# State products in four 64x64 parts of the TensorE array, with attention, gate and y laid out by batch parity, and all loops written out

### What does this kernel compute?

```python
xn = layer_norm(x) * ln_gamma + ln_beta
Q, K, V = xn @ WQ.T + bQ, xn @ WK.T + bK, xn @ WV.T + bV      # each: batch, token, 16 heads, 64
gate = silu(xn @ Wg.T + bg)
alpha = sigmoid(alpha_logit)                                 # head, 64 state rows
def step(h, qkv):                                            # token by token; h: batch, head, 64, 64
    q, k, v = qkv
    h = alpha[None, :, :, None] * h + k[:, :, :, None] * v[:, :, None, :]
    return h, einsum('bhi,bhij->bhj', q, h)
o = scan(step, zeros, (Q, K, V)) * gate
x = layernorm(x + o.reshape(batch, seq, 1024) @ WO.T + bO + x)
# second layer: shared gated MLP + the best 2 of 8 experts, weighted, added to x; layernorm
shared = (silu(x @ sw1) * (x @ sw2)) @ sw3
w, idx = top_k(softmax(x @ rw + rb), 2)                      # w divided by its sum
routed = sum over the two experts of w * (silu(x @ ew1[e]) * (x @ ew2[e])) @ ew3[e]
x = layernorm(x + shared + routed)
```

### Which lines change?

The state is stored as 64 columns for each batch, the two heads' blocks one above the other. The product of state and query is made for each batch and head in a 64x64 part of the array: rows by head h, columns by batch parity r. `ps_o`, the gate and `og` are laid out accordingly: partitions 64r to 64r+63 hold batches of parity r, and the two heads stand side by side, `ps_o` with one PSUM bank for each head. Attention times v keeps its 128x64 parts, with the columns now chosen by r; the gate projection is four matmuls of 128x64 instead of one of 128x128; y is eight matmuls of 64x128 in two row halves, each half into a bank of its own, instead of four of 128x128. `ps_t` and `ps_s` go, since `ps_o` and `ps_y` now take two banks each: transposes, logits and ranks use `ps_qg`, and the key-value product uses `ps_kv`, with waits to match, and comes after attention times v. VectorE does the gating ahead of the state update, which is one instruction of 128x256 instead of two of 64x256. Every hardware loop on every engine is written out. The weights wo and bg are loaded in four pieces each.

```diff
-        wo_sb = sb("wo_sb", [P, NP, P])
+        wo_sb = sb("wo_sb", [P, NP, 2, P])
...
-        state_of = [sb(f"state{half}", [P, NP, NB, P]) for half in range(HALVES)]
+        state_of = [sb(f"state{half}", [P, NP, NB, DH]) for half in range(HALVES)]
...
-        ps_t, ps_s, ps_o, ps_y = (ps(n, [P, NB, P]) for n in ("ps_t", "ps_s", "ps_o", "ps_y"))
+        ps_o, ps_y = (ps(n, [P, 2, NB, P]) for n in ("ps_o", "ps_y"))
+        qg_rows = ps_qg[:].rearrange("p (b t) -> p b t", b=NB)
+        kv_flat = ps_kv[:].rearrange("p b t -> p (b t)")
+        xnT_by = xnT[:].rearrange("p (i r) t -> p r i t", r=2)
...
             def project_q(n, p):
                 pe.wait_ge(gate_done, n)
+                pe.wait_ge(kbar_done, n)
                 pe.matmul(ps_qg[:], wq_sb[:, p, :], flat(xnT), start=True, stop=True).then_inc(q_ready, 1)
 
-            def project_kgv(n, p):
+            def project_kgv(n, p, states):
                 pe.wait_ge(v_done, n)
+                pe.wait_ge(state_done, states)
                 pe.matmul(flat(ps_kv), wk_sb[:, p, :], flat(xnT), start=True, stop=True).then_inc(k_ready, 1)
                 pe.wait_ge(q_done, n + 1)
-                pe.matmul(ps_qg[:], wg_sb[:, p, :], flat(xnT), start=True, stop=True).then_inc(g_ready, 1)
+                for h in range(2):
+                    for r in range(2):
+                        last = pe.matmul(ps_qg[DH * r:DH * r + DH, 2 * P * h:2 * P * h + 2 * P], wg_sb[:, p, DH * h:DH * h + DH],
+                                         xnT_by[:, r], start=True, stop=True, skip_group_check=True)
+                last.then_inc(g_ready, 1)
...
             def scores(n, u):
 
+                pe.wait_ge(kd_done, n + 1)
+                pe.wait_ge(gate_done, n + 1)
+                for b in range(NB):
+                    last = pe.transpose(qg_rows[:, b, :], kd[:, u, b, :], ident[:])
+                last.then_inc(kT_ready, 1)
                 pe.wait_ge(a_masked, 2 * n + 2)
                 pe.wait_ge(qd_done, n + 1)
-                pe.wait_ge(kd_done, n + 1)
-                for b in range(NB):
-                    last = pe.transpose(ps_t[:, b, :], kd[:, u, b, :], ident[:])
-                last.then_inc(kT_ready, 1)
...
-                for b in range(NB):
-                    pe.matmul(ps_o[:, b, :], state[:, p, b, :], qd[0][:, u, b, :], start=(b == 0), stop=False,
-                              skip_group_check=True)
+                for i in range(NB // 2):
+                    for r in range(2):
+                        for h in range(2):
+                            rows = slice(DH * h, DH * h + DH)
+                            pe.matmul(ps_o[DH * r:DH * r + DH, h, i, :], state[rows, p, 2 * i + r, :], qd[0][rows, u, 2 * i + r, :],
+                                      start=(i == 0), stop=False, skip_group_check=True)
+
+                pe.wait_ge(v_done, n + 1)
+                pe.wait_ge(a_masked, 2 * n + 4)
+                for i in range(NB // 2):
+                    for h in range(2):
+                        for r in range(2):
+                            last = pe.matmul(ps_o[DH * r:DH * r + DH, h, i, :], v_sb[:, u, 2 * i + r, DH * h:DH * h + DH],
+                                             att[:, h, 2 * i + r, :], start=False, stop=(i == NB // 2 - 1), skip_group_check=True)
+                last.then_inc(o_ready, 1)
 
                 pe.wait_ge(kbar_done, n + 1)
-                pe.wait_ge(v_done, n + 1)
+                pe.wait_ge(v_done, n + 1 + (p < NP - 1))
                 for b in range(NB):
                     for h in range(2):
                         own = slice(DH * h, DH * h + DH)
-                        last = pe.matmul(ps_s[own, b, 0:DH], kbar[:, u, b, own], v_sb[:, u, b, own], start=True, stop=True,
-                                         skip_group_check=True)
+                        last = pe.matmul(kv_flat[own, DH * b:DH * b + DH], kbar[:, u, b, own], v_sb[:, u, b, own],
+                                         start=True, stop=True, skip_group_check=True)
                 last.then_inc(kv_ready, 1)
-
-                pe.wait_ge(a_masked, 2 * n + 4)
-                for b in range(NB):
-                    for h in range(2):
-                        last = pe.matmul(ps_o[DH * h:DH * h + DH, b, :], v_sb[:, u, b, DH * h:DH * h + DH],
-                                         att[:, h, b, :],
-                                         start=False, stop=(b == NB - 1), skip_group_check=True)
-                last.then_inc(o_ready, 1)
...
-                for b in range(NB):
-                    last = pe.matmul(ps_y[:, b, :], og[:, u, b, :], wo_sb[:, p, :], start=(p == 0 and b == 0),
-                                     stop=(p == NP - 1 and b == NB - 1), skip_group_check=True)
+                for h in range(2):
+                    for i in range(NB // 2):
+                        for r in range(2):
+                            rows = slice(DH * r, DH * r + DH)
+                            last = pe.matmul(ps_y[:, r, i, :], og[rows, u, 2 * h + i, :], wo_sb[rows, p, h, :],
+                                             start=(p == 0 and h == 0 and i == 0),
+                                             stop=(p == NP - 1 and h == 1 and i == NB // 2 - 1), skip_group_check=True)
...
             for half in range(HALVES):
-                with pe.Fori(half * CH + (half == 0), half * CH + CH) as g:
+                for g in range(half * CH + (half == 0), half * CH + CH):
                     group(half, g)
...
-                act.activation(flat(gate[:, u]), ps_qg[:], ACT.Silu, bias=bg_sb[:, p:p + 1]).then_inc(gate_done, 1)
+                for h in range(2):
+                    last = act.activation(flat(gate[:, u, 2 * h:2 * h + 2]), ps_qg[:, 2 * P * h:2 * P * h + 2 * P], ACT.Silu,
+                                          bias=bg_sb[:, h, p:p + 1])
+                last.then_inc(gate_done, 1)
...
-                        for h in range(2):
-                            rows = slice(DH * h, DH * h + DH)
-                            s = state[rows, p, :, rows]
-                            last = dve.scalar_tensor_tensor(s, s, pw[rows, 7, 0, p:p + 1], ps_s[rows, :, 0:DH], ALU.mult, ALU.add)
-                        last.then_inc(state_done, 1)
+                        s = state[:, p].rearrange("p b j -> p (b j)")
+                        dve.scalar_tensor_tensor(s, s, pw[:, 7, 0, p:p + 1], kv_flat[:, 0:NB * DH], ALU.mult, ALU.add)\
+                           .then_inc(state_done, 1)
...
-                        next_state()
+                        gated()
...
-                        gated()
+                        next_state()
```

More of the change, by code:

```diff
@@ L71, in attention_and_experts @@
         wq_sb, wk_sb, wv_sb, wg_sb = (sb(n, [P, NP, P]) for n in ("wq_sb", "wk_sb", "wv_sb", "wg_sb"))
-        wo_sb = sb("wo_sb", [P, NP, P])
-        bq_sb, bk_sb, bg_sb = (sb(n, [P, NP]) for n in ("bq_sb", "bk_sb", "bg_sb"))
+        wo_sb = sb("wo_sb", [P, NP, 2, P])
+        bq_sb, bk_sb = (sb(n, [P, NP]) for n in ("bq_sb", "bk_sb"))
+        bg_sb = sb("bg_sb", [P, 2, NP])
         bv_sb = sb("bv_sb", [P, NP, P])
@@ L170, in attention_and_experts, with flat @@
         x_parts, z_parts = sem("x_parts"), sem("z_parts")
-        small = [(gamma_sb, gamma), (beta_sb, beta), (bq_sb, bq), (bk_sb, bk), (bg_sb, bg)]
-        loads = [(wg_sb, wg), (wv_sb, wv), (wo_sb, wo), (rw_sb, rw)]
+        def flat(t):
+            return t[:] if len(t.shape) == 2 else t[:].rearrange("p a b -> p (a b)") if len(t.shape) == 3 \
+                else t[:].rearrange("p a b c -> p (a b c)")
+        halves = [(slice(DH * r, DH * r + DH), h, slice(DH * h, DH * h + DH)) for h in range(2) for r in range(2)]
+        small = [(flat(gamma_sb), gamma), (flat(beta_sb), beta), (flat(bq_sb), bq), (flat(bk_sb), bk)]
+        small += [(bg_sb[rows, h, :], bg[own, :]) for rows, h, own in halves]
+        loads = [(flat(wg_sb), wg), (flat(wv_sb), wv)]
+        loads += [(wo_sb[rows, :, h, :], wo[own, :].rearrange("p (n d) -> p n d", n=NP)) for rows, h, own in halves]
+        loads += [(flat(rw_sb), rw)]
         experts = [(s1_sb, s1), (s2_sb, s2), (s3_sb, s3), (up_sb, e_up), (down_sb, e_down)]
@@ L176, in attention_and_experts @@
         ALL_CONSTS = 16 * (len(loads) + len(biases))
-        def flat(t):
-            return t[:] if len(t.shape) == 2 else t[:].rearrange("p a b -> p (a b)") if len(t.shape) == 3 \
-                else t[:].rearrange("p a b c -> p (a b c)")
         phase = ctx.enter_context(ExitStack())
@@ L190, in _ @@
             for dst, src in small:
-                sp.dma_start(flat(dst), src).then_inc(small_loaded, 16)
+                sp.dma_start(dst, src).then_inc(small_loaded, 16)
             for dst, src in biases:
@@ L212, in _ @@
             group(0)
-            with sp.Fori(1, G - 1) as g:
+            for g in range(1, G - 1):
                 group(g)
@@ L237, in x_transposes @@
                 for b in range(NB):
```

(72 more changed lines are left out.)

### Where does the old version spend its time?

One profiled execution on the slowest core, in us unless ns is written; L12 is line 12 of the kernel. 1 busy time (PEld: TensorE's weight loads), 2 busy tenths in 40 slices (PEclk: granted clock), 3 DMA queues, 4 the chain that ended last, 5 costly groups with the idle time before them and its releaser, 6 DMA issues. The chain is left out here.

```text
span 1729.0 us, 49254 instructions
## 1 busy us (share of the span) xinstructions
PE 1560.9 (90%) x18603; PEld 1094.6 (63%) x18604; DVE 964.9 (56%) x2432; ACT 407.9 (24%) x903; POOL 866.1 (50%) x1051
## 2 busy tenths in 40 slices
PE   5999999998999899999999999999945989898886
PEld 3777666676767677676767676676732555555453
DVE  6566555565656465666656566565652333333487
ACT  1121112121212212121212212122212444443211
POOL 5445454545555455546556454555451444444455
PEclk9999999999999999999999999999976999999998
DMA  4000000000000100000010000000021222222343
GB/s 177 2 20 12 24 15 20 15 20 15 20 30 10 28 12 23 15 20 15 22 31 10 26 11 24 14 20 15 20 79 44 63 65 63 62 65 60 102 165 136
DMA packets 58000, 68.70 MB, mean 40 GB/s; under 512 B 10176, under 2 KB 42306, under 8 KB 57568
## 3 DMA queue, kind: packets, MB, share of 16 engines
q1 hardware_dynamic: 48480, 46.16, 8.9%
q0 software_dynamic: 8480, 17.13, 3.1%
q10 hardware_dynamic: 864, 2.63, 0.4%
HBM read 37.74 MB, written 28.66 MB: 38 GB/s over the span
## 5 line engine op out<-in xcount | busy, mean ns | idle before, releaser
L486 POOL TENSOR_TENSOR qd<-q_sb,q_decay 128x512 f32<-128x512 f32 (+3 forms) x516 | 429.8, 863 | 448.5 <-ACT q_sb L419 442.1
L419 ACT ACTIVATE q_sb<-ps_qg,bq_sb 128x512 f32<-128x512 f32 x129 | 88.6, 687 | 709.8 <-PE ps_qg L243 709.8
L1019 POOL DMA_INDIRECT y_dram<-ye,xs x136 | 133.6, 982 | 179.7 <-DVE ye L1008 133.6
L772 DVE TENSOR_TENSOR att<-ps_a,mask 128x512 int32<-128x512 int32 x256 | 164.7, 685 | 58.7 <-PE ps_a L269 58.7
L252 PEld LDWEIGHTS ps_kv<-wv_sb,xnT 128*128 128x128 f32 x1032 | 125.5, 191 | 88.3 <-DVE kd L601 87.8
L783 DVE SCALAR_TENSOR_TENSOR state<-state,pw,ps_s 64x256 f32<-64x256 f32 x256 | 122.5, 478 | 104.4 <-PE ps_s L287 102.6
L613 DVE TENSOR_TENSOR v_sb<-ps_kv,bv_sb 128x512 f32<-128x512 f32 x129 | 89.0, 690 | 143.6 <-PE ps_kv L252 143.6
L539 POOL DMA_INDIRECT xs_dram<-erows,slot x128 | 126.0, 984 | 69.0 <-issue 34.8
L243 PE MATMUL ps_qg<-xnT,wq_sb 128*128 128x512 f32 x258 | 154.6, 683 | 1.0 <-issue 1.0
L269 PE MATMUL ps_a<-qd,kd 64*32 64x96 f32 (+3 forms) x8192 | 146.4, 243 | 8.1 <-issue 8.1
L601 DVE SCALAR_TENSOR_TENSOR kd<-ps_kv,bk_sb,k_decay 128x512 f32<-128x512 f32 x129 | 96.6, 749 | 93.6 <-PE ps_kv L247 93.1
(11 more groups left out here) (178 smaller groups left out, 2192.8 us busy)
## 6 DMA issues: line engine op xcount, KB each, us to landing
xs<-xs_dram SPq DMA_DIRECT2D x144, 66.0 KB, 1.8
state<-y_dram SPq DMA_DIRECT2D x16, 512.0 KB, 3.7
x_in<-x SPq DMA_DIRECT2D x17, 256.0 KB, 3.2
x_res<-x SPq DMA_DIRECT2D x16, 256.0 KB, 2.8
x_dram<-erows SPq DMA_DIRECT2D x16, 256.0 KB, 2.6
kbar<-x_dram SPq DMA_DIRECT2D x16, 256.0 KB, 3.9
out<-v_sb SPq DMA_DIRECT2D x16, 256.0 KB, 2.1
xs_dram<-pad SPq DMA_DIRECT2D x39, 66.0 KB, 1.9
```

The source lines that it names most:

```text
L486: last = pool.tensor_tensor(qd[a][:, u], q_sb[:, u, :, BL * a:P], decay, ALU.mult)
L772: dve.tensor_tensor(att[:, h].bitcast(I32), ps_a[h][:].bitcast(I32), mask[:].unsqueeze(1).to_broadcast([P, NB, P]), ALU.bitwise_and)\
L1019: pool.indirect_dma_start(out=y_dram, out_offset=bass.IndirectOffsetOnAxis(xs[:, v, P:P + 1].bitcast(U32), 0), in_=ye[:, v, :], in_offset= ...
```

### What were the times without the change?

| | |
|---|---|
| time, median of 3 runs | 1726.72 us (1726.47 to 1727.33) |
| the profiled execution | 1731.05 us, its span 1729.0 us |
| TensorE matmul busy over the span | 1560.9 us, 90%, 18603 instructions |
| VectorE, ScalarE, GpSimd busy | 964.9 us (56%), 407.9 us (24%), 866.1 us (50%) |
| attention stage | about the first 1300 us |
| instructions executed | 49254; instruction queues fetched 2.69 MB and 0.10 MB |

### Did it help?

Run time went down by 3.8%.

| | before | changed |
|---|---|---|
| time, median | 1726.60 us (1722.62 to 1727.33, 4 runs) | 1659.99 us (1657.39 to 1665.37, 4 runs) |
| ratio | | 0.9623, 95% interval 0.9593 to 0.9652 |
| span of the profiled execution | 1729.0 us | 1656.4 us |
| TensorE matmul busy | 1560.9 us, 90% | 1532.2 us, 93% |
| matmul instructions | 18603 | 21425 |

The account below looks back on a forecast made before the run. The prediction took TensorE to bound the attention stage, 1165 of 1230 us busy. It summed 1726.7 - 64 (state product) - 40 - 5 (loops) + 13 (waits) = 1631 us and predicted 1630 us, range 1598 to 1672.

Parts of the forecast that it names:

- The loops: Attention stage: without loops the stop at each group's first transposes goes, 40 us in 14 stops; expert and last stages may give 5.
- The state product: Attention stage on TensorE: four 64x64 parts each stream half the columns, 1.14 to about 0.57 us, some 64 us over 128 steps.
- Attention, key-value product, gate and y keep their columns per part: Attention stage on TensorE: these four products keep their columns per part, hence their time.
- y's two 64x128 halves run side by side, and its weight loads fit: y on TensorE: 16 weight loads of 128 columns must hide in 1.16 us; predicted to just fit.
- Waits from sharing a bank: Attention stage: q waits for VectorE's transposed-key read, slack nil; state update late in routing steps; 0.1 us a step, 13 us.
- Slower by y's halves: y on TensorE: 64x128 halves don't overlap, adding 1.16 us a step, 148 us, about 1779 us; chance of slower 0.06.

### Why the forecast held, and where its sum was wrong

The main cause of the measured gain of 67 us, from 1726.6 to 1660.0 us, is that the loops were written out. With that alone, and the old layout, the kernel took 1645.2 us against 1729.0 before: 83.7 us. The new array layout, the smaller parts of TensorE's array for the state product and what goes with them, costs about 15 us on top of it: 1660.0 us against 1645.2, or 19 us by the ratios to before, 0.962 and 0.951, whose intervals do not touch. The prediction, 1630 us with a chance of 0.91 of faster, had the time in its range of 1598 to 1672 us, and that was luck. It gave the layout 51 us net (64 us less 13 us of waits) and the loops 45. The layout came out 66 us worse than that and the loops 39 us better, and the two errors nearly cancel.

**The loops, put at 40 us of stops in the attention stage and 5 us behind it.** The mechanism was right, and the forecast of 45 us in all is about half of the 83.7 us measured. TensorE stood still for 2.8 to 3.3 us each of the 13 times that its loop went back to its start, and for 0.5 us or less where the loop was left. That was read from the profile as 40 us. What was missed stood in the granted clock of the same profile: behind one such stop it was 0.57 over 7 us, and it fell to half during or behind 11 of the 13, for 61 us in all. An estimate from that: half a clock over 61 us costs at most 31 us. Between the first and the last q projection the kernel before took 1247.1 us, without loops 1184.0: 63.1 us. Of that the stops are 48.5 us, in whose place 10.3 us of waiting for GpSimd's queries came to light, so 38 us net, and the 25 us that remain go with the slow clock. With only TensorE's own attention loop kept the time was 1708.0 us, 62.8 us more than with none, so it is that engine's loop that costs, and the loops that the other engines run beside it add nothing to it: with TensorE's loop kept, the same stretch took 1246.4 us with the other loops written out and 1247.1 us with them kept. The stages behind the attention gave 18 to 20 us rather than 5; which of their loops did was not tried.

What TensorE stops for can be read from the instruction queue. The profile of the kernel before from 573 to 575 us, where a stop begins at 573.4 us, has one transfer on it:

```profile
q8 instruction: 1, 0.02, 3.7%
```

At each of the 13 stops, and at each of the 13 with only TensorE's loop kept, a transfer of 16 KB started on this queue between 0.1 us before and 0.5 us after TensorE fell idle. It took 0.9 to 1.4 us, and the next matmul came 1.8 to 2.1 us after its end. With the loops written out transfers of the same size come about every 9 us and TensorE does not stop for them. So the stop goes with loading the loop's first instructions again; this is read from the times and was not tried by itself.

The Trainium skill, page "Advanced Engine Details and Errata", section "Control Flow Timing", gives a branch always taken about 51 ns. The trace shows some 3 us each time TensorE's loop goes back over a body of about a thousand matmuls, so for such a loop the branch by itself is no measure of the cost.

**The state product, put at 0.5 us a step, on the path.** This step was right in kind, with 0.39 us measured. Its stage, from its first matmul to the first of the next stage, fell from 986 to 598 ns. With half of the product left out in the old layout the stage fell by 447 ns and the kernel by 48.2 us (1645.2 to 1597.0), so time saved there does reach the end.

**Attention, key-value product, gate and y keep their columns per part, "hence their time".** This is the step that failed. Columns per part set the pace within a stage, but between two stages that use the array in different shapes TensorE loses time. Before, a step had four such changes; now it has eight: q and k on 128x128, gate 128x64, v 128x128, state 64x64, attention and key-value 128x64, y 64x128, transposes 128x128, scores 64x32. Medians from the first matmul of a stage to the first of the next, over the 15 steps of the fifth pair of heads, in which TensorE has no routing work:

```
stage        old layout, no loops   changed kernel
q            963 ns                 933 ns
k            941                    952
gate         962                   1014
v            957                   1088
state        986                    598
attention    976                    924   (now ahead of the key-value product)
key-value    515                    564
y            995                   1092
transposes   530                    585
scores       994                   1045
sum         8819                   8795
```

The state stage gives 388 ns, and the nine others together take 364 ns back, so that a step is all but as long as before. Of these, 51 ns are the scores, behind which q now waits for the shared bank; that these are waits too short to be listed is read from the trace and was not tried. The other 313 ns are the sum over the eight stages that remain. q and attention got shorter, by 30 and 52 ns; the others grew, and those that grew by more than 11 ns have a change of shape that is new at one end or at both. TensorE's timeline of the kernel before at full clock and then of the changed kernel, each over such a step:

```profile
639.24 1.12 PE L252 MATMUL ps_kv<-wv_sb,xnT 128*128 128x128 f32 x8
640.20 1.06 PE L279 MATMUL ps_o<-qd,state 128*128 128x128 f32 x8
641.18 0.69 PE L287 MATMUL ps_s<-v_sb,kbar 128*64 128x64 f32 x16
641.70 1.04 PE L294 MATMUL ps_o<-att,v_sb 128*64 128x128 f32 x16
642.67 1.16 PE L304 MATMUL ps_y<-wo_sb,og 128*128 128x128 f32 x8
643.67 0.60 PE L261 MATMUL ps_t<-ident,kd 128*128 128x128 f32 x4
```

```profile
711.35 1.16 PE L266 MATMUL ps_kv<-wv_sb,xnT 128*128 128x128 f32 x8
712.44 0.67 PE L297 MATMUL ps_o<-qd,state 64*64 64x128 f32 x16
713.04 1.09 PE L305 MATMUL ps_o<-att,v_sb 128*64 128x128 f32 x16
713.96 0.64 PE L314 MATMUL ps_kv<-v_sb,kbar 128*64 128x64 f32 x16
714.53 1.16 PE L326 MATMUL ps_y<-wo_sb,og 64*128 64x128 f32 x16
715.62 0.66 PE L274 MATMUL ps_qg<-ident,kd 128*128 128x128 f32 x4
716.21 1.06 PE L284 MATMUL ps_a<-qd,kd 64*32 64x128 f32 x64
```

v takes 1.09 us to the start of the next stage instead of 0.96, now that a gate of another shape stands ahead of it and a 64x64 part behind it, and y 1.09 instead of 1.00, with no wait named on any of these lines. The single matmuls in the trace say where. From the start of the last matmul of v, and of y, to the first of the next stage it is 112 ns where the shape stays and 203 to 205 ns where it changes. The rest is inside the stage behind a change: from its first matmul's start to its last's, v takes 883 instead of 846 ns and the transposes 383 instead of 328. Three runs bear the reading out. Six more changes of shape a step, with the same products, cost 131.5 us (171 ns each); two more around the gate in the old layout cost 5.9 us (23 ns each); two fewer around the gate in the changed kernel gave 11.6 us (45 ns each).

The Trainium skill, page "TensorEngine Tiling (Array Packing)", section "Key Properties", says "Mode switching requires drain", and that the tiles execute independently. By the first, every stage of another shape pays once; the trace agrees that a change costs time, with the 23 to 171 ns above. By the second, four 64x64 parts run side by side; the trace agrees there too, with 598 ns for what took 986.

**y's two 64x128 halves run side by side, and its weight loads fit.** Right. y's 16 matmuls took 1.16 us as its 8 did before; from the start of the first to that of the last it is 890 ns instead of 883, and what the stage lost is the change of shape behind it.

**Waits from sharing a bank, put at 13 us.** About right in gross. q waited 8.3 us in all for VectorE to read the transposed keys, nearly all of it in the one step of a group in which VectorE also sums z, and attention waited 5.4 us for the masked scores, now that the key-value product no longer stands ahead of it. With the waits too short to be listed, the stage of the scores, behind which q waits, grew by 12 us over the whole attention stage. Against that, 9.6 us of waits for the decayed queries, which the old order shows without its loops, went, because the transposes now come ahead of that wait. From the second q projection to the last of the attention stage the new layout takes 1178.6 us and the old one without loops 1175.2: 3.4 us more in sum.

**The first steps, left out of the sum.** TensorE reached the second q projection at 34.5 us instead of 27.3 us, 7.3 us later. Its first k projection waited for the constants to land:

```profile
25.07 2.08 PE L257 MATMUL ps_kv<-xnT,wk_sb 128*128 128x512 f32 x2 [7.70 <-DMA rb_sb<-rb]
```

wo is now loaded as four pieces of 256 KB, 1 MB in all where it was 512 KB, and the queue that carries it moved 2832 packets instead of 864. The last constant, the routing bias, landed 16.4 us after its issue instead of 9.8 us. That these loads cause the wait is read from the trace and was not tried by itself. The 3.4 and 7.3 us make up the difference between the two profiled spans, 1656.4 and 1646.3 us, to within 0.6 us; the medians of the timed runs lie 14.8 us apart, and the 5 us between those two figures stay open.

**Slower by y's halves, 1779 us.** It did not happen. The serious threat to the gain was the other one, many small losses between stages, which the prediction did not name.

### What carries over to other kernels?

Before cutting a product into smaller parts of TensorE's array, count the changes of shape that the new order of stages has in a step and price each at what the trace shows for such a change, here 20 to 170 ns: four more of them, with the waits of a shared bank, gave back nearly all of the 388 ns that the state product saved. Put stages of one shape next to each other where the data allow it. Where the profile shows TensorE idle at a loop's end, look at the granted clock of the microseconds behind it as well; and when a change has two parts, measure each alone, since here the part without a headline earned more than the whole.

### What did the runs show of the hardware that was not expected?

- TensorE stopped for 2.8 to 3.4 us each time a hardware loop over about a thousand matmuls went back to its start, 13 times in each of two kernels, while 16 KB of instructions were fetched. The granted clock fell to half during or behind 11 of the 13, as in the 0.57 over 7 us shown above; the same kernel with its loops written out keeps 1.00 from 60 to 1190 us.
- A change between array shapes cost 171 ns when the stages between are two to four instructions long (six more a step: 131.5 us over 128 steps), and 23 to 45 ns around a gate projection that lasts a microsecond. In the first case the next shape's first matmul started 93 to 100 ns later than at the old shape's pace. Around the gate it was 94 ns behind it and 10 ns ahead of it, and 46 ns came back inside the gate's own stage. Why the two differ was not tried.
- The kernel with 46884 instructions and no loops fetched 2.51 MB and 0.48 MB through its two instruction queues and showed no stop for want of them in the attention stage.
